# A vision tower on one core: the mixing's constant row moves to TensorE, the subtraction of gate scores to GpSimd

## The diff under test

GpSimd no longer adds the constant row to the kept rows. The constant is split into two 16-bit rows, the high part in row 0 and the remainder in row 32 of a tile, and a matmul with `one_rows` (ones in rows 0 and 32) adds both in PSUM ahead of the mixing's products. VectorE's subtraction of all pairs of gate scores is done by GpSimd, at the same step (13); the comparison moves from step 14 to 15 and the count from 15 to 16.

```diff
-        GSCORES, COMPARE, AHEAD, COUNT, GEXP, SELECT, TOTAL, WEIGH = 13, 13, 14, 15, 17, 17, 18, 18
+        GSCORES, COMPARE, AHEAD, COUNT, GEXP, SELECT, TOTAL, WEIGH = 13, 13, 15, 16, 17, 17, 18, 18
...
-            def constant(r, u, w, nt):
...
-                    nc.gpsimd.tensor_tensor(rows, rows, row, ALU.add).then_inc(S["cadd"], 1)
...
+            def compare(r, u, w, nt):
+                g3 = gs[0:w, 0:nt, :]
+                other = g3[:, :, None, :].broadcast_to([w, nt, E, E])
+                own = g3[:, :, :, None].broadcast_to([w, nt, E, E])
+                pool.wait_ge(S["gate_ready"], r + 1)
+                if past(r, 1):
+                    pool.wait_ge(S["gcount"], r)
+                nc.gpsimd.tensor_tensor(gcmp[0:w, 0:nt, :].rearrange("p t (e j) -> p t e j", j=E), other, own,
+                                        ALU.subtract).then_inc(S["gdiff"], 1)
...
-            expert_blocks(pool, [(CONST, constant), (RSTD, rstd), (LOW, low)], chunk)
+            expert_blocks(pool, [(RSTD, rstd), (LOW, low), (COMPARE, compare)], chunk)
...
             nc.vector.tensor_tensor(cvec[:, :, :], mix_out(1, P), wb_bc[:, None, :].broadcast_to([P, B, C]),
-                                    ALU.add).then_inc(S["mB"], 1)
+                                    ALU.add).then_inc(S["cvec"], 1)
+            dve.wait_ge(S["cvec"], 1)
+            nc.vector.tensor_copy(cvec_pair[:, :, :], cvec[:, :, :]).then_inc(S["cvec"], 1)
+            dve.wait_ge(S["cvec"], 2)
+            nc.vector.tensor_tensor(cvec_pair[32:33, :, :], cvec[32:33, :, :], cvec_pair[32:33, :, :],
+                                    ALU.subtract).then_inc(S["mB"], 1)
...
                 dve.wait_ge(S["y_done"], r + 1)
-                dve.wait_ge(S["cadd"], r + 1)
...
-            def compare(r, u, w, nt):
-                g3 = gs[0:w, 0:nt, :]
-                other = g3[:, :, None, :].broadcast_to([w, nt, E, E])
-                own = g3[:, :, :, None].broadcast_to([w, nt, E, E])
+            def highest(r, u, w, nt):
                 dve.wait_ge(S["gate_ready"], r + 1)
-                nc.vector.tensor_tensor(gcmp[0:w, 0:nt, :].rearrange("p t (e j) -> p t e j", j=E), other, own,
-                                        ALU.subtract).then_inc(S["gdiff"], 1)
-                nc.vector.reduce_max(gmx[0:w, 0:nt], g3, AX).then_inc(S["gmax"], 1)
+                nc.vector.reduce_max(gmx[0:w, 0:nt], gs[0:w, 0:nt, :], AX).then_inc(S["gmax"], 1)
...
             def mix(r, u, w, nt):
                 if past(r, 1):
                     pe.wait_ge(S["y_ready"], r)
+                shared = cvec_pair[:, bass.ds(r // NB, 1), :].broadcast_to([P, nt, C]) if w == P else cvec_pair[:, 0:nt, :]
+                nc.tensor.matmul(ps_y[0:w, 0:nt * C], one_rows[:, 0:w], shared, start=True, stop=False, skip_group_check=True)
...
-                    nc.tensor.matmul(dst, toks, m_h, start=True, stop=False)
-                    ins = nc.tensor.matmul(dst, toks, m_l, start=False, stop=True)
+                    nc.tensor.matmul(dst, toks, m_h, start=False, stop=False, skip_group_check=True)
+                    ins = nc.tensor.matmul(dst, toks, m_l, start=False, stop=True, skip_group_check=True)
```

More of the change, by code:

```diff
@@ L122, in swin_linattn_moe @@
         cvec = sb("cvec", [P, B, C])
+        cvec_pair = sb("cvec_pair", [P, B, C], F16)
         h2 = [sb(f"h2{i}", [P, NT, C]) for i in range(2)]
@@ L195, in swin_linattn_moe @@
                  "h_done h_ready lstats lmean lveps lrstd lnorm lhi llo t_done t_copied g_done "
-                 "mA mB ends_done ends_copied gram_right mp_sum mp_hi y_done y_ready cadd xa_ready xb_ready gate_done gate_ready "
+                 "mA mB ends_done ends_copied gram_right mp_sum mp_hi y_done y_ready cvec xa_ready xb_ready gate_done gate_ready "
                  "gdiff gmax gahead gshift gcount gsel gtotal grec comb_ready cls_in kept vb_done vb_ready gexp "
@@ L462, in _ @@
             pool.wait_ge(S["mB"], MB)
-            def constant(r, u, w, nt):
-                if w == P:
-                    rows = res[:, bass.ds(r * NT, NT), :]
-                    row = cvec[:, bass.ds(r // NB, 1), :].broadcast_to([P, NT, C])
-                    nc.gpsimd.tensor_tensor(rows, rows, row, ALU.add).then_inc(S["cadd"], 1)
-                else:
-                    nc.gpsimd.tensor_tensor(res_t[0:w, :, :], res_t[0:w, :, :], cvec[0:w, :, :],
-                                            ALU.add).then_inc(S["cadd"], 1)
             def rstd(r, u, w, nt):
@@ L857, in _ @@
             expert_blocks(dve, [(MIXED, mixed), (STATS, stats), (MOMENTS, moments), (EPSILON, epsilon), (NORMAL, normal),
-                                (GSCORES, gate_scores), (COMPARE, compare), (AHEAD, ahead), (COUNT, count), (SELECT, select),
+                                (GSCORES, gate_scores), (COMPARE, highest), (AHEAD, ahead), (COUNT, count), (SELECT, select),
                                 (TOTAL, total), (WEIGH, weigh)], chunk)
```

## The program it belongs to

```python
h = tok_ref(x, ...)                      # windowed attention over 4 x 56 x 56 tokens of 64 channels
h = concatenate([cls_tok, h], axis=1)    # 4 x 3137 tokens
h = h + attn_ref(layernorm(h), ...)      # linear attention: for each batch a 64 x 64 matrix and a constant row
h = h + ffn_ref(layernorm(h), ...)       # 8 experts, the 2 best of each token

def ffn_ref(x, Wg, bg, W1, b1, W2, b2):
    gate_scores = einsum('bsd,ed->bse', x, Wg) + bg
    topk_scores, topk_idx = top_k(gate_scores, 2)
    topk_probs = softmax(topk_scores)
    combine = sum(topk_probs[..., None] * one_hot(topk_idx, 8), axis=-2)
    out = zeros_like(x)
    for e in range(8):
        hid = relu(einsum('bsd,hd->bsh', x, W1[e]) + b1[e])
        out = out + combine[..., e:e+1] * (einsum('bsh,dh->bsd', hid, W2[e]) + b2[e])
    return out
```

## The kernel as it stood

| what | value |
|---|---|
| median of 3 runs | 719.44 us |
| the profiled execution's own time, and its span | 721.62 us, 719.8 us |
| VectorE (DVE) busy, 550 to 600 us | 49.02 of 50 us |
| TensorE (PE) busy, 550 to 600 us | 47.79 of 50 us |
| GpSimd (POOL) busy, 550 to 600 us | 43.94 of 50 us |
| ScalarE (ACT) busy, 550 to 600 us | 40.20 of 50 us |
| granted TensorE clock from 355 to 700 us | 1.00 |
| subtraction of score pairs, DVE L813 | 663 ns |
| constant row's addition, POOL L469 | 736 ns |
| matmul of the bias rows of an expert, PE L1053 | 273 ns |

### Its profile

One profiled execution on the slowest core, in us unless ns is written; L12 is line 12 of the kernel. 1 busy time (PEld: TensorE's weight loads), 2 busy tenths in 40 slices (PEclk: granted clock), 3 DMA queues, 4 the chain that ended last, 5 costly groups with the idle time before them and its releaser, 6 DMA issues.

```text
span 719.8 us, 40430 instructions
## 1 busy us (share of the span) xinstructions
PE 630.3 (88%) x16428; PEld 483.3 (67%) x16428; DVE 599.5 (83%) x1787; ACT 504.3 (70%) x1132; POOL 513.5 (71%) x694
## 2 busy tenths in 40 slices
PE   3698999999999757756999999999999999999995
PEld 2587887888788756644666666666666666666665
DVE  3564677877978399955999999999999999999993
ACT  3665588878976244432788887888878888878884
POOL 5454467757664166632888888888888888888887
PEclk9999967757666555555999999999999999999998
DMA  6122212111200000000000000000000000000000
GB/s 177 30 68 68 68 38 69 40 45 39 63 20 15 4 1 1 0 1 1 10 10 10 8 7 13 9 7 7 7 7 15 7 7 7 7 15 7 9 10 13
DMA packets 22366, 16.97 MB, mean 24 GB/s; under 512 B 14377, under 2 KB 20010, under 8 KB 22314
## 3 DMA queue, kind: packets, MB, share of 16 engines
q1 hardware_dynamic: 22314, 16.27, 8.6%
HBM read 9.84 MB, written 3.21 MB: 18 GB/s over the span
## 4 chain that ended last, share of the span: by engine, by line
PE 34%; POOL 25%; issue 16%; DVE 14%; ACT 7%; POOLq 1%; DMA 1%; SPq 0%; ACTq 0%; DVEq 0%
POOL yc L487 12%; POOL acc L493 10%; PE ps L909 9%; PE ps L922 9%; DVE ln_n L325 4%; PE ps L893 4%; DVE hl L855 2%; POOL xt L335 2%; DVE smax L301 2%; PE ps L874 2%; ACT hh L613 2%; DVE h L735 1%; ACT ye L621 1%; ACT xa L602 1%; PE ps L876 1%
## 5 line engine op out<-in xcount | busy, mean ns | idle before, releaser
L855 DVE SCALAR_TENSOR_TENSOR hl<-ps,hh 128x512 f16<-128x512 f32 (+1 forms) x400 | 258.8, 666 | 6.1 <-ACT hh L613 2.7
L613 ACT ACTIVATE hh<-ps 128x512 f16<-128x512 f32 (+1 forms) x400 | 232.9, 587 | 37.7 <-PE ps L1046 37.2
L1061 PEld LDWEIGHTS ps<-f_h,hh 128*128 128x128 f16 x1600 | 147.4, 98 | 75.7 <-DVE hl L855 38.3
L1061 PE MATMUL ps<-f_h,hh 128*128 128x64 f16 x1600 | 181.9, 193 | 17.5 <-DVE hl L855 17.5
L1063 PE MATMUL ps<-f_h,hl 128*128 128x64 f16 x1600 | 182.0, 193 | 0.0
L1062 PE MATMUL ps<-f_l,hh 128*128 128x64 f16 x1600 | 182.0, 193 | 0.0
L1062 PEld LDWEIGHTS ps<-f_l,hh 128*128 128x128 f16 x1600 | 143.9, 98 | 19.9
L1045 PE MATMUL ps<-xa,w_h 128*128 128x512 f16 (+1 forms) x400 | 151.2, 378 | 0.0
L487 POOL TENSOR_TENSOR yc<-ye,comb 128x256 f32<-128x256 f32 (+1 forms) x200 | 130.5, 652 | 29.0 <-ACT ye L621 11.2
L1046 PE MATMUL ps<-xb,w_l 128*128 128x512 f16 (+1 forms) x400 | 150.9, 377 | 0.0
L1063 PEld LDWEIGHTS ps<-f_h,hl 128*128 128x128 f16 x1600 | 144.2, 98 | 0.0
(11 more groups left out here) (148 smaller groups left out, 1402.2 us busy)
## 6 DMA issues: line engine op xcount, KB each, us to landing
xf<-in_x SPq DMA_DIRECT2D x24, 224.0 KB, 3.7
xv<-xs SPq DMA_DIRECT2D x28, 112.0 KB, 2.0
out_dram<-acc SPq DMA_DIRECT2D x24, 128.0 KB, 2.0
stage<-in_f SPq DMA_DIRECT2D x12, 128.0 KB, 3.2
xf<-in_x SPq DMA_DIRECT2D x8, 112.0 KB, 2.7
stage<-in_fb SPq DMA_DIRECT2D x4, 128.0 KB, 3.3
late_consts<-in_late SPq DMA_DIRECT2D x1, 357.0 KB
score_tables<-in_tables SPq DMA_DIRECT2D x1, 344.0 KB, 5.4
```

What stands on the lines that cost most here:

```text
L613: nc.scalar.activation(hh[e % 2][:, m, 0:n], z_src(e, m, n), ACT.Relu).then_inc(S["h_hi"], 1)
L855: nc.vector.scalar_tensor_tensor(hl[e % 2][:, m, 0:n], z_src(e, m, n), 0.0, hh[e % 2][:, m, 0:n], ALU.max, ALU.subtract).then_inc(S["h_lo" ...
L1061: nc.tensor.matmul(dst, hi, f2_h[:, f * NM + m, :], start=False, stop=False, skip_group_check=True)
```

## Forecast, written ahead of the run

VectorE was taken to bound the expert stage at 15.10 us per block; freeing 0.59 us, limited by the other engines and the comparison's wait, gives 14.7 us, so 0.4 x 25 = 10 us gained: 709.5 us, between 702 and 717.

## Timing with the edit

Slower: a run takes 1.3% more time than it did.

The changed kernel takes 728.61 us (727.11 to 733.17, 4 runs), against 720.13 us of the kernel before in the same comparison (716.12 to 721.94, 4 runs): a ratio of 1.0128, 95% interval 1.0086 to 1.017. It is slower, by 1.3%. The profiled execution took 727.11 us. Two of the kernels further down had one slow run each (720.0 us without any subtraction, 726.01 us with the fill), which their medians count and their ratios leave out; without it the medians would be 709.42 and 715.78 us.

What follows compares the result with a forecast made beforehand.

Steps and rivals of the forecast that it cites:

- 0.59 us of a block is freed: Expert stage, VectorE: the next instruction starts 0.59 us after the subtraction, so moving it frees at most 14.8 us over 25 blocks.
- VectorE sets the pace, and nothing else does at 15.1 us: Expert stage: VectorE sets the 15.10 us per 512-token block, with GpSimd close behind and TensorE nearly full.
- the 14.6 and 14.3 us: Expert stage, per block after the change: GpSimd's operations and hand-offs sum to about 14.6 us, TensorE's stream to about 14.3.
- Taking the subtraction away is worth 0.59 us per block: Expert stage: without the subtraction VectorE alone would do a block in 14.5 us, 0.59 us being freed.
- GpSimd's load stays as it was, so the move costs nothing there: GpSimd, expert stage: the constant's 736 ns addition goes and a subtraction estimated at 650 to 750 ns comes.
- the 14.7 us of the forecast: Expert stage: predicted block time after the change, against 15.10 us before, gaining 10 us over 25 blocks.
- The comparison's wait for GpSimd costs 0.2 us in some blocks: VectorE, expert stage: the comparison now also waits for GpSimd, costing perhaps 0.2 us in some blocks.
- TensorE's added matmul costs about 0.1 us on a nearly full engine: TensorE, expert stage: one more matmul per block, like the bias rows' of 273 ns, overlaps neighbours and costs about 0.1 us.
- The longer start is paid for: Before the first block: two more short VectorE operations are paid by the constant's addition GpSimd no longer does.
- The strongest way to the other side was a slow subtraction on GpSimd (1.3 us): GpSimd's subtraction takes 1.3 us or more; blocks over 15.2 us, kernel near 723 us; slower by over 1% had 0.09.

## Review

### Why the prediction was wrong: it counted two engines' times as if they could run side by side

The forecast was 709.5 us, a gain of 10 us; the kernel became 8.5 us slower (728.61 against 720.13 us, ratio 1.0128).

**The main cause.** VectorE sets the pace of the expert stage, and its instructions that read two operands in SBUF do not run beside a GpSimd instruction that reads SBUF: whichever starts second waits until the other ends. (Its operations with a constant or with one number per partition, which add the layernorm's epsilon and normalise, were held up too.) The moved subtraction lengthened GpSimd's unbroken run of such instructions just where VectorE has three of its own. The subtraction of the maxima went from 175 to 347 ns, the comparison from 411 to 826 ns, the selection from 174 to 393 ns (0.69 us in ten of 24 blocks, else 0.18 us). From gate scores to selection VectorE needs 4.28 us where it needed 4.05 us with the subtraction still on it. The number that shows it: one more GpSimd subtraction of 0.61 us, on spare tiles and waited for by nobody, made a kernel of 713.97 us take 738.73 us; a fill of 0.60 us in its place, which reads nothing, made it take 716.28 us. (The kernel of 713.97 us has the constant row on TensorE and the subtraction still on VectorE.)

The account closes. From the 15.14 us of a block before, 0.59 us goes with the subtraction and 0.24 us with the constant's addition (see below), and 0.81 us of waits comes: 15.12 us, and the short blocks measure 15.11 us. The long ones have 0.77 us more, between the selection and the end of the normalisation, and measure 15.89 us.

The Trainium skill's page "SBUF — State Buffer", section "Who interferes with whom", states this: a VectorE instruction with two SBUF inputs contends with a GpSimd instruction that reads SBUF, not with one that only writes it, and the one that comes second is blocked until the first is done. This case's traces agree: the subtraction of the maxima took 0.18 us under the fill and 0.59 us under the extra subtraction, and the comparison 0.41 us under the fill and 0.89 us under the product that followed the extra subtraction. The page also lets a VectorE instruction with at most one SBUF input, outside the two-port modes, go free. The traces agree here too: the residual operation, with its other operand in PSUM, kept 677 to 681 ns in all kernels.

**"0.59 us of a block is freed", step by step:**

- *VectorE sets the pace, and nothing else does at 15.1 us.* Right. With the constant row on TensorE and the subtraction left out altogether, the block fell from 14.90 to 14.68 us, so the stage could go faster. Whether GpSimd and TensorE would allow the 14.6 and 14.3 us put down to them no run shows, since none went below 14.68 us.
- *Taking the subtraction away is worth 0.59 us per block.* This term was too large. Even with nothing given to GpSimd it was worth 0.22 us (713.97 to 710.28 us), since the subtraction of the maxima then came under GpSimd's running sum and took 0.53 instead of 0.18 us. Of the 663 ns, 0.25 us had itself been such a wait: in the first block the instruction takes 0.42 us.
- *GpSimd's load stays as it was, so the move costs nothing there.* This is the step that failed and made a loss of the gain. With the subtraction on neither engine (and the comparison a step earlier) the block takes 14.68 us, and with it on GpSimd 15.43 us: 0.75 us, where the forecast had only 0.2 us in some blocks. That 14.68 us is the 14.7 us of the forecast, for a kernel that does no subtraction at all, is luck: 0.37 us too much for the subtraction, less 0.24 us that the constant's move brought unforeseen. The sizes on GpSimd were nearly right (610 ns, against an estimate of 650 to 750 and the addition's 736 ns), the conclusion was not. The addition itself stood beside residual operations of VectorE, which read PSUM; the subtraction stands where VectorE reads two operands in SBUF. Place counts, not load: GpSimd was idle longer after the change (26.8 us before its products instead of 21.5, in 300 us).
- *The comparison's wait for GpSimd costs 0.2 us in some blocks.* The place was right, the size and the reason were not: 0.41 us in nearly every block, and the extra subtraction on spare tiles, for whose result nobody waits, did the same (0.89 us instead of 0.41).
- *TensorE's added matmul costs about 0.1 us on a nearly full engine.* It costs nothing that shows: with the constant's move alone the kernel took 713.97 us, 1.0% faster than before. The forecast had put no gain down to this half, though it has one, 0.24 us per block: with the addition gone GpSimd is idle when VectorE adds the epsilon, which takes 0.15 instead of 0.32 us.
- *The longer start is paid for.* Open: the first gate scores came at 333.69 us (335.58 before), but kernels with the same start have them between 331.49 and 335.48 us.
- *The strongest way to the other side was a slow subtraction on GpSimd (1.3 us).* It ended on the other side, but not this way: 610 ns. The reason given, that VectorE needed as long for 256 elements (663 ns) as for 512, was mostly the wait between the two engines, misread as the cost of broadcast operands: without it the subtraction takes 0.42 us.

The two halves together: the constant's move gains about 5 us (719.10 to 713.97 us), the subtraction's move loses about 15 us (713.97 to 728.61 us, from two comparisons in which the kernel before took 719.10 and 720.13 us). With the addition kept on GpSimd, the subtraction's move alone made it 738.51 us.

What stays open is why long and short blocks alternate (15.9 and 15.1 us): the selection's wait of 0.51 us and 0.26 us behind it are in the long ones, but what makes the phase of the two engines repeat after two blocks was not tried. How much a version without any such meeting would gain wasn't tried either; holding GpSimd back until the comparison was done shortened the comparison to 425 ns and left the kernel at 729.23 us, as the normalisation's instructions then went from 395 to 519 ns each.

### What to carry to other kernels

When work goes from VectorE to GpSimd, do not sum each engine by itself. Look in the timeline for VectorE's instructions with two SBUF operands (and for its operations with a constant or with one number per partition) near the new place, and count each as waiting for whatever GpSimd instruction that reads SBUF is under way; an instruction whose length differs between the first block, where GpSimd is quiet, and the later ones shows that price before any change is made. Here one operand in PSUM, or a GpSimd instruction that reads nothing, avoided it.

### What the runs showed of the hardware

- A VectorE instruction that waits for GpSimd is shown as longer, not as idle ahead of it. The comparison had "0.0" idle at 411 and at 826 ns, and VectorE looks 98% busy in both kernels (49.02 and 48.85 of 50 us).
- The blocked comparison ends 0.28 us after GpSimd's instruction does (552.38 and 552.66; 559.59 and 559.87), less than its 0.41 us alone, and the blocked subtraction of the maxima and the selection, 0.17 to 0.18 us alone, end 0.05 us after it. So some 0.13 us of each passes before its wait.
- It works both ways. GpSimd's product took 0.88 instead of 0.62 us when VectorE's comparison had started 0.02 us before it.
- Not all of VectorE's instructions wait. In the kernel before, the reduction to the maxima started at 548.63 us under GpSimd's sum (548.51 to 549.30) and took its usual 0.17 us. In the kernel that holds GpSimd back until the comparison is done, the mixing's addition, one operand in PSUM and one in SBUF, started at 557.03 us under a product (556.76 to 557.38) and took its usual 0.41 us.
- The one-source instruction that adds the epsilon to 4 elements per partition waits too, 0.32 against 0.15 us. The Trainium skill's page "SBUF — State Buffer", section "Who interferes with whom", says that copies, casts and tensor-scalar operations can enter two-port modes, in which they contend with GpSimd; this is a tensor-scalar operation, and which mode it ran in no trace here shows.
